# A wavelet attention block on one core: the output written as a copy of x plus an accumulating transfer, and the next-but-one image's statistics and first chunks made during the attention

## What was changed

x has two buffers for images and a third, `residual`, that takes the block's output alone. The output in HBM is first written by four HBM-to-HBM copies of x for each image, issued by SyncE. VectorE combines the three high bands and the projection in eight passes of 128x1024 (`cross_bands`, `cross_left`, `cross_low`, `merge`) into `residual`, and GpSimd issues 16 transfers that add it to the output with `accum_op=ALU.add`. In the attention of image i, VectorE makes the statistics and chunks 0 and 1 of image i+2; chunks 2 and 3 of image i+1 follow in its convolutions. The loads of image i+2 are issued during the convolutions of image i, and those of image 1 ahead of the first fill. ScalarE's and TensorE's orders are moved to fit.

```diff
-NX = 3
+NX = 2
...
-BANK_OF = {"ss_0": 0, "ss_1": 1, "v_0": 2, "hh_0": 3, "proj_0": 6, "proj_1": 7, "mean": 6, "h1_0": 4, "h1_1": 5,
-           "var": 7, "v_1": 0, "hh_1": 1, "filt_0": 6, "h1_2": 4, "h1_3": 5, "lh_0": 2, "hl_0": 3, "filt_1": 7, "lh_1": 0,
+BANK_OF = {"mean": 4, "ss_0": 0, "ss_1": 1, "var": 5, "v_0": 2, "hh_0": 3, "proj_0": 6, "proj_1": 7, "h1_0": 4,
+           "h1_1": 5, "v_1": 0, "hh_1": 1, "filt_0": 6, "h1_2": 4, "h1_3": 5, "lh_0": 2, "hl_0": 3, "filt_1": 7, "lh_1": 0,
            "hl_1": 1, "vt_0": 6, "vt_1": 7}
...
-        x_all = sb("x_all", [P, NX, XQ])
+        x_all = sb("x_all", [P, NX + 1, XQ])
...
-        gate = sb("gate", [P, QPIX])
-        v_in = sb("v_in", [P, QPIX])
+        work = sb("work", [P, 4, QPIX])
+        gate, v_in, att, projected = (work[:, j, :] for j in range(4))
...
-        att = sb("att", [P, QPIX])
-        projected = sb("projected", [P, QPIX])
...
+        residual = x_all[:, NX, :]
+        residual_view = residual.rearrange("p (r a c e) -> p r a c e", a=2, c=HW, e=2)
...
+            def add_residual(img):
+
+                pool.wait_ge(merged, img.i + 1)
+                pool.wait_ge(copied[img.i % 2], 16 * NQ * (img.i // 2 + 1))
+                for q in range(NQ):
+                    for at, of in pieces(q):
+                        pool.dma_start(out_rows[bass.ds(C * img.i, C), of:of + RUN],
+                                       residual[C * q:C * q + C, at:at + RUN], accum_op=ALU.add).then_inc(added, 16)
...
             def step_image(img, nxt, prev):
                 if nxt is not None:
-                    low_parts(nxt)
+                    low_parts(nxt, range(0, 2))
+                if prev is not None:
+                    add_residual(prev)
+                if nxt is not None:
+                    low_parts(nxt, range(2, CH))
                     fill_low(nxt, img)
             over_images(step_image)
+            add_residual(LAST)
+            pool.wait_ge(added, 16 * X_DMAS * B)
...
-            def store(img, q):
-
-                for at, of in pieces(q):
-                    sp.dma_start(out_rows[bass.ds(C * img.i, C), of:of + RUN],
-                                 x_sb[img.place][C * q:C * q + C, at:at + RUN]).then_inc(stored[img.place], 16)
+            def copy(img, q):
+
+                run = slice(XQ * q, XQ * q + XQ)
+                sp.dma_start(out_rows[bass.ds(C * img.i, C), run].rearrange("c (r k) -> c r k", k=RUN),
+                             x_rows[bass.ds(C * img.i, C), run].rearrange("c (r k) -> c r k", k=RUN)
+                             ).then_inc(copied[img.i % 2], 16)
...
+            for q in range(NQ):
+                load(IMAGES[1], q)
...
             def step_image(img, nxt, prev):
-                if prev is not None:
-                    store_spread(prev, img)
                 after = IMAGES[img.i + 2] if img.i + 2 < B else None
                 if after is not None:
-                    need(sp, stored[after.place], 16 * X_DMAS * after.trip)
-                    for q in range(NQ):
-                        if q > 0:
-                            sp.wait_ge(scored, UNITS * img.i + (0, 1, 2, 4)[q])
+                    sp.wait_ge(stats, img.i + 1)
+                    sp.wait_ge(split, CH * (img.i + 1))
+                    for q, mark in enumerate(("ss_1", "hh_0", "h1_1", "hh_1")):
+                        wait_tile(sp, img, mark)
                         load(after, q)
+                for q, mark in enumerate(("h1_3", "hl_0", "filt_1", "vt_0")):
+                    wait_tile(sp, img, mark)
+                    copy(img, q)
                 if nxt is not None:
                     next_fills(nxt, img)
-            for q in range(NQ):
-                load(IMAGES[1], q)
             sp.wait_ge(bias_ready, 1)
             sp.dma_start(bias_parts[N:P, :], bias_low[:, :]).then_inc(bias_low_loaded, 16)
             over_images(step_image)
-            store_spread(LAST, None)
-            for p in range(NX):
-                sp.wait_ge(stored[p], 16 * X_DMAS * ((B - 1 - p) // NX + 1))
+            sp.wait_ge(added, 16 * X_DMAS * B)
...
                 log_norms(img)
+                if nxt is not None:
+                    log_variance(nxt, img)
+                    invert_deviation(nxt)
+                invert_norms(img)
+                need(act, gated, 2 * img.i)
+                value(0)
+                if nxt is not None:
+                    norm_ready(nxt)
+                    norm_low_low(nxt, 0)
                 if prev is not None:
                     need(act, merged, img.i - 1)
                     project(img, 0)
                     project(img, 1)
-                need(act, gated, 2 * img.i)
-                value(0)
                 hidden(0)
                 hidden(1)
                 if nxt is not None:
-                    log_variance(nxt, img)
-                    invert_deviation(nxt)
-                invert_norms(img)
+                    norm_bands(nxt, 0)
+                    scale_bands(nxt, 0)
                 value(1)
                 filt(0)
                 if nxt is not None:
-                    norm_ready(nxt)
-                    norm_chunk(nxt, 0)
+                    norm_chunk(nxt, 1)
                 hidden(2)
                 hidden(3)
-                if nxt is not None:
-                    norm_chunk(nxt, 1)
+                mask_queries(img)
                 filt(1)
-                need(act, merge_step, 4 * img.i)
+                need(act, merged, img.i)
                 high(0, 0)
                 high(1, 0)
-                mask_queries(img)
-                if nxt is not None:
-                    norm_low_low(nxt, 2)
+                if nxt is not None:
+                    norm_chunk(nxt, 2)
                 exp_unit(img, 0)
                 if nxt is not None:
-                    norm_bands(nxt, 2)
-                    scale_bands(nxt, 2)
+                    norm_low_low(nxt, 3)
                 exp_unit(img, 1)
                 place_values(img, 1)
                 exp_unit(img, 2)
                 if nxt is not None:
-                    norm_low_low(nxt, 3)
+                    norm_bands(nxt, 3)
                 exp_unit(img, 3)
                 if nxt is not None:
-                    norm_bands(nxt, 3)
-                exp_unit(img, 4)
-                if nxt is not None:
                     scale_bands(nxt, 3)
-                for u in range(5, UNITS):
+                for u in range(4, UNITS):
                     exp_unit(img, u)
                 if nxt is not None:
                     square(nxt)
...
+                if parts[-1] == XQ // 512 - 1:
+                    last.then_inc(stat_step, 1)
+                    dve.wait_ge(stat_step, 3 * img.i + 1)
+                    nc.vector.tensor_copy(idle[:, 0:1], eps[:, :]).then_inc(stat_step, 1)
+                    nc.vector.bn_aggr(mv[:, :], bn[:, :, :]).then_inc(stats, 1)
             def channel_mean(img, holder):
@@ -776,7 +784,10 @@
...
-            def merge_high(img, part):
-
-                n = 4 * img.i
-                lh, hl, hh = (highs[:, j, :] for j in range(3))
-                xv = x_view[img.place]
-
-                def px(t):
-                    return t.rearrange("p (r c) -> p r c", c=HW)
-
-                if part == 0:
-                    for name in ("lh_0", "hl_0", "lh_1", "hl_1"):
-                        wait_evicted(dve, img, name)
-                    nc.vector.tensor_tensor(lh, lh, hh, ALU.add).then_inc(merge_step, 1)
-                    dve.wait_ge(merge_step, n + 1)
-                    nc.vector.scalar_tensor_tensor(out=hh, in0=hh, scalar=-2.0, in1=lh,
-                                                   op0=ALU.mult, op1=ALU.add).then_inc(merge_step, 1)
-                elif part == 1:
-                    for a, op in ((0, ALU.add), (1, ALU.subtract)):
-                        dst = xv[:, :, a, :, :]
-                        last = nc.vector.tensor_tensor(dst, dst, px(hl).unsqueeze(3).broadcast_to([P, QR, HW, 2]), op)
-                    last.then_inc(merge_step, 1)
-                else:
-                    dve.wait_ge(merge_step, n + 3)
-                    a = part - 2
-                    for e, op in ((0, ALU.add), (1, ALU.subtract)):
-                        dst = xv[:, :, a, :, e]
-                        last = nc.vector.tensor_tensor(dst, dst, px((lh, hh)[a]), op)
-                    if a:
-                        last.then_inc(merge_step, 1)
-
-            def merge_low(img, holder):
+            def px(t):
+                return t.rearrange("p (r c) -> p r c", c=HW)
+
+            left, sum_at = (probs[:, j].rearrange("p w h n -> p (w h n)") for j in range(2))
+
+            def cross_bands(img):
+
+                for name in ("lh_0", "hl_0", "lh_1", "hl_1"):
+                    wait_evicted(dve, img, name)
+                nc.vector.tensor_tensor(highs[:, 0, :], highs[:, 0, :], highs[:, 2, :], ALU.add
```

(159 more changed lines are left out.)

14 lines of the change are left out of this document (2 added, 12 removed).

## The program it belongs to

```python
# x: (8, 32, 128, 128) float32
def _gn(v):                         # every channel is a group of its own
    m, s = mean(v, (2, 3)), var(v, (2, 3))
    return (v - m) / sqrt(s + 1e-5)

def block(x):
    ll, lh, hl, hh = _dwt_haar(x)                        # each 64x64
    filt = relu(conv3x3(concat(lh, hl), w_high1, groups=2))
    filt = relu(conv1x1(filt, w_high2))
    v = dwconv3x3(conv1x1(ll, w_v))
    v = v * filt + v
    q = windows(roll(ll, (-4, -4)))                      # 64 windows, 4 heads, 8 x 64
    qn = q / max(norm(q), 1e-12)
    attn = softmax((qn' @ qn + bias) * temperature)
    out = conv1x1(roll(window_reverse(windows(v) @ attn'), (4, 4)), w_proj)
    yh = relu(conv3x3(concat(lh, hl, hh), w_highout, groups=3))
    return _idwt_haar(out, *yh.split(3))                 # back to 128x128

out = x + block(_gn(x))
```

## Baseline

| | before |
|---|---|
| time, median of 3 runs | 552.78 us (549.62 to 558.38) |
| profiled execution | 550.96 us, span 549.2 us, mean granted clock 0.957 |
| TensorE busy | 451.2 us (82%) |
| VectorE busy | 435.3 us (79%) |
| ScalarE busy | 325.4 us (59%) |
| GpSimd busy | 147.7 us (27%) |
| SyncE's transfer queue | 46.71 MB, 36.3% of 16 engines |
| GpSimd's transfer queue | 4.33 MB, 3.2% of 16 engines |
| HBM | 17.08 MB read, 16.78 MB written |

### Profiler output for the unedited kernel

One profiled execution on the slowest core, in us unless ns is written; L12 is line 12 of the kernel. 1 busy time (PEld: TensorE's weight loads), 2 busy tenths in 40 slices (PEclk: granted clock), 3 DMA queues, 4 the chain that ended last, 5 costly groups with the idle time before them and its releaser, 6 DMA issues.

```text
span 549.2 us, 26192 instructions
## 1 busy us (share of the span) xinstructions
PE 451.2 (82%) x12018; PEld 253.7 (46%) x12018; DVE 435.3 (79%) x564; ACT 325.4 (59%) x494; POOL 147.7 (27%) x214
## 2 busy tenths in 40 slices
PE   0106749998999799989998999899997999899950
PEld 0105225553655355545654555445653565355520
DVE  3899175898889969896989798979899798634871
ACT  0473218953897269845994489438972698345520
POOL 7276003340245005410524052402440054100000
PEclk9999979998999899989999999989998999999975
DMA  7004910270177207740586047802872072307006
GB/s 170 6 0 104 214 37 5 79 194 8 40 190 181 67 5 170 181 121 4 134 190 151 4 99 186 189 3 52 202 171 53 5 156 66 97 4 156 4 1 153
DMA packets 25789, 52.89 MB, mean 96 GB/s; under 512 B 8432, under 2 KB 11856, under 8 KB 25680
## 3 DMA queue, kind: packets, MB, share of 16 engines
q1 hardware_dynamic: 23552, 46.71, 36.3%
q0 software_dynamic: 1792, 4.33, 3.2%
q10 hardware_dynamic: 336, 0.19, 0.1%
HBM read 17.08 MB, written 16.78 MB: 62 GB/s over the span
## 4 chain that ended last, share of the span: by engine, by line
PE 45%; SPq 18%; ACT 15%; DVE 9%; DMA 6%; issue 4%; DVEq 0%; ACTq 0%
PE scores L1075 25%; SPq L346 15%; PE bank L1075 8%; ACT quer L649 5%; DMA stack<-staged 4%; ACT probs L630 3%; PE scores L1103 3%; PE group L1165 3%; PE group L1136 3%; DMA x_all<-in_x 2%; SPq L452 2%; ACT values L641 1%; ACT highs L624 1%; DVE inv_sum L974 1%; SPq L446 1%
## 5 line engine op out<-in xcount | busy, mean ns | idle before, releaser
L1075 PE MATMUL scores<-stack,w_conv 64*32 64x512 f16 x4608 | 147.2, 409 | 20.3 <-DMA stack<-staged 20.1
L1075 PEld LDWEIGHTS scores<-stack,w_conv 64*32 64x32 f16 x4608 | 70.8, 98 | 101.5 <-issue 51.2
L371 POOL TENSOR_TENSOR staged<-low_low,staged 128x256 f16<-128x256 f32 x32 | 28.0, 875 | 316.6 <-ACT sums L554 316.6
L630 ACT ACTIVATE probs<-scores,t_unit 128x1024 f32<-128x1024 f32 x64 | 71.1, 1110 | 36.3 <-PE scores L1103 35.9
L371 POOL TENSOR_TENSOR staged<-sums,staged 128x256 f16<-128x256 f32 x96 | 81.4, 873 | 0.0
L1103 PE MATMUL scores<-quer,q_unit 32*64 32x256 f32 x1024 | 69.9, 387 | 1.8 <-ACT quer L649 1.8
L1075 PE MATMUL bank<-stack,w_conv 64*32 64x512 f16 (+1 forms) x2736 | 68.8, 346 | 0.7 <-issue 0.7
L974 DVE RECIPROCAL inv_sum<-group 128x256 f32<-128x256 f32 x32 | 56.1, 1754 | 15.4 <-PE group L1124 15.4
L1075 PEld LDWEIGHTS bank<-stack,w_conv 64*32 64x32 f16 x2736 | 58.4, 92 | 13.7 <-issue 9.2
L748 DVE BATCH_NORM_STATS2 bn<-x_all 128x6 f32<-128x512 f32 x64 | 39.0, 679 | 20.6 <-DMA x_all<-in_x 20.6
L1103 PEld LDWEIGHTS scores<-quer,q_unit 32*64 32x64 f32 x1024 | 32.6, 131 | 37.5 <-issue 23.8
(11 more groups left out here) (127 smaller groups left out, 635.5 us busy)
## 6 DMA issues: line engine op xcount, KB each, us to landing
x_all<-in_x SPq DMA_DIRECT2D x128, 128.0 KB, 3.5
out<-x_all SPq DMA_DIRECT2D x128, 128.0 KB, 2.7
stack<-staged SPq DMA_DIRECT2D x72, 132.0 KB
stack<-staged POOLq DMA_DIRECT2D x24, 132.0 KB
stack<-staged SPq DMA_DIRECT2D x24, 99.0 KB
stack<-staged SPq DMA_DIRECT2D x24, 33.0 KB
stack<-staged POOLq DMA_DIRECT2D x8, 99.0 KB
stack<-staged POOLq DMA_DIRECT2D x8, 33.0 KB
```

Of the source, the lines that this page charges most:

```text
L371: last = pool.tensor_tensor(low[:, band], whole, high[:, band], ALU.subtract)
L630: nc.scalar.activation(probs[:, u % 2], scores[u % 2][:, :, :, :], ACT.Exp, scale=t_unit[:, :]).then_inc(exped, 1)
L1075: last = nc.tensor.matmul(bank[BANK_OF[name]][C * t:C * t + C, at:at + HW * rows], w_conv[2 * C * half:2 * C * half + 2 * C, split, pair, ...
```

## Forecast, written ahead of the run

The prediction took TensorE to set the pace where the change acts, waiting between images for stack fills. Its terms, -17 - 7 - 1 + 5 + 1 = -19 us, gave 534 us, range 519 to 556.

## Measured

Change in run time: +2.1%.

The changed kernel takes 561.71 us (median of 4, 559.65 to 563.52) against 552.86 us of the kernel before: ratio 1.0214, 95% interval 1.0161 to 1.0267. The kernel is slower, by about 2%; whether by a little more or less than 2% the interval leaves open. The profiled execution has a span of 557.8 us, 8.6 us above the 549.2 us of before.

The account below looks back on a forecast made before the run.

Parts of the forecast that it names:

- Most of the fill wait goes, -17 us: Between images, TensorE's 20.1 us of waits for stack fills mostly go, as chunks are ready earlier: about -17 us.
- Image 1 is loaded before the first fills, -7 us: In the first image, TensorE's 7.6 us wait for the next image's statistics mostly goes: about -7 us.
- VectorE's lighter merge is not what ends last, so only -1 us, at the end: VectorE's merge falls from 16 to 10 us per image; only 1 us is counted, at the end.
- The end, +5 us: At the kernel's end, two combining passes, four merge passes and sixteen accumulating transfers (some 13 us) add 5 us.
- Copies and additions put more bytes on the engines that fill the stack, 1 us: On the engines that also fill the stack, more bytes from copies and additions: 1 us charged.
- My strongest other side: Slow accumulating transfers delay each fill 4 us and the end 10 us more: about 565 us; slower by over 2%: 0.13.

## Looking back

### Why the prediction was wrong

**The main cause.** The change adds 16.8 MB of HBM-to-HBM copies and turns 16.8 MB of stores into additions, on the same 16 DMA engines that carry the loads and the stack fills, and over those engines TensorE's instructions come too, 16 KB at a time. One 16 KB packet is a block of about 127 matmuls with their weight loads. In the crowded attentions the packet of a late block started moving 2.3 to 7.5 us after TensorE had begun the block before it, and TensorE stood idle until 1.2 to 1.6 us after it had moved. In six attentions TensorE was idle for 21.7 us instead of 5.1, and its matmuls took 13.5 us longer, about 10 of these because the granted clock was 0.5 for 6.83 us after the idle in three of the six. Together that is 30.1 us. With the whole change but without the copies, and with plain stores in place of the additions, the kernel took 523.2 us and its six attentions 169.3 us (167.8 before the change, 198.0 after). With the copies and additions put beside the untouched kernel before, it took 594.2 us and the attentions 198.5 us.

**"Most of the fill wait goes, -17 us": right, and undersized.** TensorE no longer waits for the stack at all, and square sums to first filter projection fell by 29.1 us over seven images. The wait itself was 20.1 us in eight images and 17.1 us in these seven; the rest is mainly the clock that the wait had cost. One such stretch of before and of after (clock in the third last column):

```profile
295.80:316.70 20.90, 18.63 (x482) 10.13 (x479) 16.75 (x31) 8.21 (x13) 0.00 (x0) 0.92 0.14 31
```

```profile
292.20:308.60 16.40, 16.40 (x474) 9.02 (x473) 12.39 (x22) 10.77 (x19) 0.00 (x0) 1.00 0.35 100
```

The mean clock of 0.92 over 21 us is 3.4 us at half clock behind the wait. It cost 1.7 us in each of six images, 10 us in all, and I had counted only the idle.

**"Image 1 is loaded before the first fills, -7 us": half right.** The 7.6 us wait inside the first convolution is gone, but its statistics are now the last thing of VectorE's set-up and the mean's matmul stands ahead of the square sums, so TensorE starts the square sums of image 0 at 60.5 us instead of 53.1, after 9.45 us of idle (shown as "issue"; VectorE's aggregate ends just before it):

```profile
54.72 4.83 DVE L755 BATCH_NORM_STATS2 bn<-x_all 128x6 f32<-128x512 f32 x8
...
59.65 0.36 DVE L760 BATCH_NORM_AGGREGATE mv<-bn 128x2 f32<-128x48 f32 x1
60.11 0.56 PE L1043 MATMUL scores<-mv,q_mean 128*128 128x1 f32 x2 [9.45 <-issue]
```

Up to the square sums of image 1, what was left of all gains (the 3.0 us of the first fill wait and its clock are in it too) is -4.8 us with the full traffic and -7.7 us without copies and accumulation (113.9 against 121.5 us).

**"VectorE's lighter merge is not what ends last, so only -1 us, at the end": right that it was not the limit, but the 1 us did not come.** 49 us less of busy time did not bring the last projection forward: the last attention took 31.7 us against 31.2, with 1.4 us of idle for instructions in it. At the end, where the 1 us was booked although the +5 us below already held these passes, they took 7.2 us against 4.5, and from the projection to the first transfer it was 10.3 us against 8.4.

**"The end, +5 us": under half the size.** It was +11.3 us. I had priced the sixteen accumulating transfers at 13 us: 8.5 us of issuing, from five fills in 2.67 us, and a slower landing. The issuing was about right (they start 0.50 us apart). But the last landed 16.2 us after the first started (11.6 us for plain transfers from GpSimd in the same place, 11.1 us for SyncE's stores before), and then came the 4.4 us of GpSimd's closing DRAIN, for which I had no term: in the kernel before it lay beside image 7. In sum +1.8 us up to the first transfer, +5.1 us for the landing, +4.4 us for the DRAIN.

**"Copies and additions put more bytes on the engines that fill the stack, 1 us": the step that failed.** It cost 30.1 us, and not by way of the stack. The 1 us was set without a number behind it, and I looked for the price only in the transfers that the kernel itself waits for, the fills. I did not count among the users of those engines the instruction stream, which the page of the profile lists in its queue table (94 packets, 1.54 MB). My strongest other side, fills delayed by 4 us each and a slow end, gave a time of 565 us. That this lies near the measured 561.7 us is luck: the fills were never late again, and of its mechanism only the slow end came true, in part.

Put together: predicted -17 - 7 - 1 + 5 + 1 = -19 us; measured in the profiled executions -29.1 - 4.8 + 0.6 + 30.1 + 0.4 + 11.3 = +8.5 us (8.6 us by the spans).

**What stays open.** Why a 16 KB packet starts late is not separated: its request can wait in the queue of its DMA engine, or behind work on the descriptors. How the loss divides between copies and accumulation is not settled either: copies with plain transfers took 546.5 us, accumulating transfers without copies 534.1 us, neither 523.2 us, both 561.7 us, with intervals of some 3 to 7 us to either side. Whether smaller or differently spread copies would do less harm was not tried.

### What to carry to other kernels

In a kernel whose TensorE executes over a hundred small matmuls in five microseconds, the instruction stream is a customer of the DMA engines with a deadline. Before adding traffic "beside" the compute, look at how much of the time the engines are completely full where TensorE is dense (the mean share hardly told the two kernels apart), and count idle time marked "issue" that recurs at a fixed number of instructions; a transfer that no one waits for can be the one that costs. Replacing a store by a copy and an accumulating transfer doubles the HBM bytes and puts the longer transfer, and GpSimd's closing 4.4 us with it, at the very end of the kernel, where nothing hides them.

### What was not expected of the hardware

- At the end of a block of about 254 matmuls and weight loads TensorE stood still for up to 3.4 us with all operands ready (2.99 us in the changed kernel, 3.38 and 3.41 us in two of the variants), and went on 1.2 to 1.6 us after the block's packet.
- An idle piece of 2 to 3 us in the attention was followed in three cases by 6.83 us at the granted clock of 0.5; a fourth, of 2.32 us, was not.
- GpSimd's closing DRAIN took 4.39 to 4.40 us in each of the five kernels in which GpSimd issued the last transfers, accumulating or plain, and followed their landing.
- Sixteen accumulating transfers of 128 KB from GpSimd started as fast as plain ones (0.50 against 0.48 us apart), but the last landed 16.2 us after the first started, against 11.6 us; over all images the median from issue to landing was 8.0 us against 4.4 us (both beside the copies).
- GpSimd's own subtractions of 128x256 show a mean of 2046 ns instead of 873 ns in the changed kernel, 1921 ns with accumulating transfers and no copies, 1163 ns with plain transfers and no copies, 1009 ns with plain transfers and copies. The long ones go with the accumulation, not with the copies, but their records overlap (96 of them cover 134.9 us in the changed kernel, 81.4 us before), so the mean overstates what they cost. They were off the path here.
